# Sixteen halo tokens in layer 0's experts: a second row group in the far expert loop instead of a packed matmul block after it

## The chip, the cores and the metric

One Trainium2 chip, one program on all 8 cores. Cores 2b and 2b+1 share batch element b: each owns half of its 512 tokens and the two work without talking to each other. The metric is the device time in microseconds of the slowest core.

## The reference

Four layers, each a cross attention over a 154-token context and then a feed-forward block, on x of shape (4, 512, 128), all with residuals and layer norms. The change touches only layer 0's feed-forward block, a mixture of 8 experts of which each token uses its two best:

```python
def _L0_ffn_ref(x, wg1, bg1, wg2, w_in, w_out):      # E = 8 experts, hidden 256, K = 2
    xt = x.reshape(-1, d)
    g = jax.nn.gelu(xt @ wg1 + bg1, approximate=False)
    probs = jax.nn.softmax(g @ wg2, axis=-1)
    top_vals, top_idx = jax.lax.top_k(probs, K)
    gates = jnp.zeros_like(probs).at[jnp.arange(n)[:, None], top_idx].set(top_vals)
    h = jax.nn.gelu(jnp.einsum('nd,edh->enh', xt, w_in), approximate=False)
    o = jnp.einsum('enh,ehd->end', h, w_out)
    return jnp.einsum('ne,end->nd', gates, o)
...
    x = x + _L0_ffn_ref(_layernorm(x, axis=-1), ...)
```

Layer 1's feed-forward block has a convolution over three neighbouring tokens. A core therefore needs a few tokens of the other half up to that point: the halo.

## The kernel before

A core works on two slots of tokens. NEAR (slot 1) has 256 tokens, two row groups of 128. FAR (slot 0) has 128 tokens and the 16 halo tokens (HR = 16), so `rows(FAR)` is (128, 16) and its transposed tiles have 144 columns (`COLS`).

Each engine has one stream of instructions in an order written out by hand. TensorE (PE) fills PSUM banks of two rings of four: ring A (`act_bank`) is emptied by ScalarE (ACT), ring V (`dve_bank`) by VectorE (DVE). `open_a` and `open_v` make PE wait until the fill four places earlier has been released; `wait_a` waits for ScalarE to have handled one named fill. All matmuls named here are float32, and each appears in the trace as two instructions. `keep_warm` issues matmuls with no use of their own.

Layer 0's feed-forward block is `l0_ffn`, run for FAR and then for NEAR:

- PE transposes the normed tokens (`norm_t`), ScalarE copies them to `XT`, PE makes the gate hidden layer, ScalarE its Gelu into `GT`, PE the logits (`l0_logits`).
- `up(e)` issues two `expert_up` matmuls (weights stationary, 144 or 256 token columns moving), ScalarE's `hidden` puts their Gelu into a tile, and `expert_down` multiplies the hidden tile (stationary, tokens as its columns) by the two halves of `w_out` (128 moving columns). The order on PE is `up(e+1)`, something from `beside(e)`, then `expert_down(e)`.
- VectorE's `expert_sums` adds each expert's product, times the gate column, to `X` (L1651). The gates come from `l0_gates`: a chain of small VectorE operations with one operation on GpSimd (POOL) in it, `gate_exps` (L1439).

In FAR, `expert_down` and `expert_sums` handle only the first 128 tokens. The halo's part:

- The 144-column hidden tiles of all 16 (expert, half) pairs are kept (`HTF`). After the loop `halo_down` takes the last 32 columns of each (16 to 31 of these are the halo) and runs 16 matmuls of 32 stationary columns, placed by `tile_position` at four column positions: expert 4·half+j writes to PSUM partitions 32j on.
- The halo's gates have to lie on the same partitions: ScalarE writes the halo's `GT` columns eight times over (L1076, a second Gelu beside L1074), so that the logits and gates of tile 1 exist on all 128 partitions, and `halo_gate_columns` picks from them (L1657, L1658).
- `halo_experts` weighs the two halves (L1663, L1664), `halo_sum` on PE folds the four partition groups into one with the constant `tok32`, and L1668 adds the result to the halo rows of `X`. `halo_sum` stands in NEAR's `l0_ffn` after `up(0)`.

VectorE's order around it: `l0_gates(FAR)`, `expert_sums(FAR)`, `halo_experts`, `layer_norm(FAR)`, `l0_gates(NEAR)`, `expert_sums(NEAR)`. Beside NEAR's experts the next attention layer begins: PE transposes the new FAR norm (before `expert_down(1)`), projects queries (before 2), and makes `natural_scores` and `halo_scores` (before 4 and later). VectorE's `queries(FAR)` stands ahead of expert 2 and `halo_queries` (L1786, writes `QHX`, which `halo_scores` waits for) ahead of expert 3.

Of the kernel before, what the change touches and what calls it, by code (L numbers as in the profile page):

```python
# [36 lines left out]
ALU = mybir.AluOpType  # L37
# [39 lines left out]
def columns(fields):  # L77
# [8 lines left out]

PACKS = dict(
    ident=[("ident", P)],
    consts=[("blk", P), ("ind8", RB), ("tok16", HR), ("tok32", HR), ("rsel", P), ("ind16", H), ("jind", H), ("jrem", H), ("ind4", J), ("desc", NE)],
    ctx=[("CT", C), ("CT4", J * W), ("CN", D), ("CL", D), ("EM", 2)],  # L90
    **{f"l0_{i}": ([("wg1", 32), ("wg2", NE), ("bg1", 1)] if i == 0 else []) + [(f"w_in{i}", (b - a) * HID0), (f"w_out{i}", (b - a) * 2 * D)]
       for i, (a, b) in enumerate(L0_CHUNKS)},
# [14 lines left out]
def constants():  # L107

    p = np.arange(P)[:, None]
    q = np.arange(P)[None]  # L110
    h = np.arange(H)[None]
    parts = dict(
        ident=p == q,
        blk=p // E8 == q // E8,
        rsel=(q % W == p) & (p < CR),
        ind16=p // E8 == h,
        jind=p // W == h % J,
        jrem=(p // W == h % J) & (p % W < CR),
        ind8=p // RL == np.arange(RB)[None],
        tok16=p % HR == np.arange(HR)[None],  # L120
        tok32=p % W == HR + np.arange(HR)[None],
        ind4=p // W == np.arange(J)[None],
        desc=NE - np.arange(NE)[None] + 0 * p,
    )
    return {k: v.astype(np.float32) for k, v in parts.items()}


def build(nc, t, out):
    ctx = ExitStack()
    with ctx:  # L130
# [78 lines left out]
        shared = sb("probs_or_hidden", [P, 2 * (J + 1) * 2 * P])  # L209
        PT = [shared[:, i * (J + 1) * 2 * P:(i + 1) * (J + 1) * 2 * P] for i in range(2)]  # L210
        HT = shared[:, 0:NHT * 2 * P].rearrange("p (n c) -> p n c", n=NHT)
        HTF = shared[:, 0:2 * NE * COLS[FAR]].rearrange("p (n c) -> p n c", n=2 * NE)
        UT = two("UT", [P, 2 * P])
        ATT = slots("ATT", [P, 2, D])
        AT = slots("AT", [P, 2 * P], tile=columns_of)
# [3 lines left out]
        PNL = two("PNL", [CR, 2 * P])  # L219
        GT = two("GT", [32, 2 * P])  # L220
        GATE = slots("GATE", [P, 2, NE])
        halo_gates = sb("halo_gates", [P, 2, J])
        halo_gate = sb("halo_gate", [P, 2])

        XR = two("XR", [P, 2, D])
        halo_part = XR[FAR]
        XQ = two("XQ", [P, 2, D], BF16)
        XQT = two("XQT", [P, 2 * P], BF16)
        SB_ = two("SB", [P, 2 * P])
# [64 lines left out]
        x_added = [sem(f"x_added{s}") for s in range(len(COLS))]  # L294
        l0_shift = sem("l0_shift")
        l0_shifted, l0_exps = sem("l0_shifted"), sem("l0_exps")
        halo_gated = sem("halo_gated")
        kn_ready, kh_ready, kbn_ready, kb_ready = (sem(n) for n in ("kn_ready", "kh_ready", "kbn_ready", "kb_ready"))
        kms_ready, krt_ready = sem("kms_ready"), sem("krt_ready")
        qsq_ready = sem("qsq_ready")  # L300
# [47 lines left out]
        def spread(i, half):  # L348
# [4 lines left out]
            return (SPREAD[i].rearrange("p e (h r) -> p e h r", h=H)[:, e],  # L353
                    ATT2[:, i, :].rearrange("p (e h o) -> p e h o", e=E8, o=1)[:, e].broadcast_to(shape),
                    w["ind8"].rearrange("p (x o r) -> p x o r", x=1, o=1).broadcast_to(shape))

        def hidden_of(n, n_cols):

            return HTF[:, n, :] if n < 2 * NE else HT[:, n % NHT, 0:n_cols]

        a_no, v_no = {}, {}

# [18 lines left out]
        def _(pe):  # L381
# [87 lines left out]
            def expert_down(n, wts, s):  # L469
                wait_a("hidden", n + len(wts) - 1)  # L470
                b = open_v("down", n)
                for i in range(1 if s == FAR else len(rows(s))):
                    for m, wt in enumerate(wts):
                        last = mm(b[:, i * D:(i + 1) * D], tile(hidden_of(n + m, COLS[s]), i), wt, start=m == 0, stop=m == len(wts) - 1)
                last.then_inc(dve_filled, 1)

            def halo_down():

                b = open_v("halo_down")
                for half in range(2):  # L480
                    for m in range(2):
                        for j in range(J):
                            e = half * J + j
                            h = HTF[:, 2 * e + m, COLS[FAR] - W:COLS[FAR]]
                            last = mm(b[W * j:W * j + W, half * D:(half + 1) * D], h, w_out[e][:, m * D:(m + 1) * D], start=m == 0, stop=m == 1, tile_position=(0, W * j))
                last.then_inc(dve_filled, 1)

            def halo_sum():

                pe.wait_ge(halo_gated, 1)  # L490
                b = open_v("halo_sum")
                mm(b[0:HR, 0:D], w["tok32"], halo_part[:, 1, :]).then_inc(dve_filled, 1)

            def weight_sums():

# [4 lines left out]
            def l0_ffn(s, beside):  # L500
                norm_t(1, s)
                wait_a("XT", 1, s)
                wait_loaded(pe, "l0_0")
                b = open_a("GT", s)
                mm(b[0:32, 0:COLS[s]], w["wg1"], XT[s][:, 0:COLS[s]]).then_inc(act_filled, 1)
                base = s * 2 * NE

                def up(e):
                    for i, (a, _) in enumerate(L0_CHUNKS):
                        if s == 0 and e == a:  # L510
                            wait_loaded(pe, f"l0_{i}")
                    for k in range(2):
                        expert_up(base + 2 * e + k, s, w_in[e][:, k * P:(k + 1) * P])

                up(0)
                if s == NEAR:
                    halo_sum()
                wait_a("GT", s)
                b = open_v("l0_logits", s)
                mm(b[:, 0:NE], GT[s][:, 0:P], w["wg2"])  # L520
                mm(b[:, NE:2 * NE], GT[s][:, P:2 * P], w["wg2"]).then_inc(dve_filled, 1)
                for e in range(NE):
                    if e + 1 < NE:
                        up(e + 1)
                    beside(e)
                    expert_down(base + 2 * e, [w_out[e][:, k * D:(k + 1) * D] for k in range(2)], s)
                if s == FAR:
                    halo_down()


            def kv_products(a):
# [492 lines left out]
        def _(act):  # L1024
# [34 lines left out]

            def hidden(n, n_cols, bias=None):  # L1060
                b = bank("hidden", n)
                o, i = hidden_of(n, n_cols), b[:, 0:n_cols]
                ins = act.activation(o, i, ACT.Gelu) if bias is None else act.activation(o, i, ACT.Gelu, bias=bias)  # L1063
                ins.then_inc(act_free, 1)

            def l0_ffn(s, beside):
                norm_t(1, s)
                b = bank("GT", s)
                if s == 0:
                    wait_loaded(act, "l0_0")  # L1070
                if s == NEAR:
                    act.activation(GT[s][:], b[0:32, 0:2 * P], ACT.Gelu, bias=w["bg1"]).then_inc(act_free, 1)
                else:
                    act.activation(GT[s][:, 0:P], b[0:32, 0:P], ACT.Gelu, bias=w["bg1"])  # L1074
                    halo = b[0:32, P:P + HR].rearrange("p (o t) -> p o t", o=1).broadcast_to([32, P // HR, HR])
                    act.activation(GT[s][:, P:2 * P].rearrange("p (o t) -> p o t", t=HR), halo, ACT.Gelu, bias=w["bg1"]).then_inc(act_free, 1)  # L1076
                for k in range(2):
                    hidden(s * 2 * NE + k, COLS[s])
                for e in range(NE):
                    if e + 1 < NE:  # L1080
                        for k in range(2):
                            hidden(s * 2 * NE + 2 * (e + 1) + k, COLS[s])
                    beside(e)
# [427 lines left out]
        def _(dve):  # L1511
# [117 lines left out]
            def l0_gates(s):  # L1629
                L, M = lg[s], gm[s]  # L1630
                b = bank("l0_logits", s)
                free(cp(L[:, 0], b[:, 0:2 * NE].rearrange("p (t e) -> p t e", e=NE)))
                freed()
                link(red(M[:, 0, :], L[:, 0], AX, ALU.max))
                tt(L[:, 5], L[:, 0], over(M[:, 0, :], NE), ALU.subtract).then_inc(l0_shifted, 1)
# [10 lines left out]
            def expert_sums(s, base, per, beside=lambda e: None):  # L1646
                for e in range(NE):
                    beside(e)
                    b = bank("down", base + per * e)
                    for i, k in ((0, P),) if s == FAR else enumerate(rows(s)):  # L1650
                        last = stt(X[s][0:k, i, :], b[0:k, i * D:(i + 1) * D], GATE[s][0:k, i, e:e + 1], X[s][0:k, i, :], ALU.mult, ALU.add)  # L1651
                    free(last)
                    freed()

            def halo_gate_columns():

                link(tt(halo_gates[:], GATE[FAR][:, 1, :].rearrange("p (x j) -> p x j", j=J), w["ind4"].rearrange("p (o j) -> p o j", o=1).broadcast_to([P, 2, J]), ALU.mult))  # L1657
                link(red(halo_gate[:], halo_gates[:], AX, ALU.add))  # L1658

            def halo_experts():  # L1660

                b = bank("halo_down")
                link(ts(halo_part[:, 0, :], b[:, 0:D], halo_gate[:, 0:1], None, ALU.mult))  # L1663
                free(stt(halo_part[:, 1, :], b[:, D:2 * D], halo_gate[:, 1:2], halo_part[:, 0, :], ALU.mult, ALU.add))  # L1664
                freed()
                dve.sem_inc(halo_gated, 1)
                b = bank("halo_sum")
                free(tt(X[FAR][0:HR, 1, :], X[FAR][0:HR, 1, :], b[0:HR, 0:D], ALU.add))  # L1668
                freed()

            def weight_means():

# [440 lines left out]


            def beside_l0_far(e):
                if e == 1:
                    halo_gate_columns()
                if e == 2:
                    weight_means()

# [36 lines left out]
            keys1()  # L2157
            l0_gates(FAR)
            expert_sums(FAR, 0, 2, beside_l0_far)
            halo_experts()  # L2160
            layer_norm(FAR)
            l0_gates(NEAR)
            expert_sums(NEAR, 2 * NE, 2, beside_l0_near)
# [98 lines left out]
```

## Time and profile before

| | |
|---|---|
| median of 2 runs | 173.3 us (173.18 to 173.43) |
| the profiled execution's own time | 172.4 us |
| its span, slowest core (7) | 170.6 us |
| spans of the eight cores | 169.2 to 170.6 us |
| granted TensorE clock, all cores | 1.000 |
| PE / PE weight load busy | 160.6 / 130.0 us |
| DVE / ACT / POOL busy | 124.4 / 88.5 / 59.8 us |

The span runs from the first to the last instruction of the core; the program's time is 1.8 us longer. Times below are microseconds from the span's start on core 7.

### The profile page before, as it was taken

The numbers are of one execution on the slowest core, as the hardware profiler recorded it, in microseconds if no ns is written. First come the engines' busy times: TensorE is split into PE (matmuls) and PEld (weight loads), VectorE is DVE, ScalarE is ACT, GpSimd is POOL, SyncE is SP. The second block draws the span as 40 slices with busy tenths as digits, with TensorE's granted clock in tenths as the row PEclk, the third lists the DMA queues.
The fourth block names the chain that finished last, engine by engine and source line by source line (L and its number), as shares of the span: only waits on it lengthen the run. The fifth ranks groups of instructions, "written<-read, shape, count | busy, mean of one in ns | idle before, by whom it ended". The sixth has DMA issues, their size and how long they took to land.

```text
span 170.6 us, 3783 instructions; the slowest of 8 cores (169.2 to 170.6 us)
## 1 busy us (share of the span) xinstructions
PE 160.6 (94%) x1332; PEld 130.0 (76%) x1332; DVE 124.4 (73%) x464; ACT 88.5 (52%) x241; POOL 59.8 (35%) x105
## 2 busy tenths in 40 slices
PE   6799999899899999999999999999999898999994
PEld 6676788588678875565677898979988796776993
DVE  6558776367978788975657996779568799835782
ACT  3068655243233651067546676339046764877581
POOL 8601189339910896012001000310426625301340
PEclk9999999999999999999999999999999999999999
DMA  4999970000000000000000000000000000000001
GB/s 79 258 301 348 393 254 1 4 0 0 0 0 6 0 0 0 4 0 4 0 0 0 6 0 0 19 0 15 0 2 4 0 6 0 0 0 4 0 4 31
DMA packets 2962, 7.43 MB, mean 44 GB/s; under 512 B 368, under 2 KB 1664, under 8 KB 2816
## 3 DMA queue, kind: packets, MB, share of 16 engines
q1 hardware_dynamic: 2768, 7.12, 13.1%
q8 instruction: 11, 0.18, 0.4%
q10 hardware_dynamic: 176, 0.07, 0.2%
q14 instruction: 7, 0.06, 0.1%
HBM read 6.93 MB, written 0.13 MB: 41 GB/s over the span
## 4 chain that ended last, share of the span: by engine, by line
PE 69%; DVE 14%; ACT 5%; POOL 4%; issue 3%; DMA 3%; POOLq 1%; SPq 0%; DVEq 0%
PE act_bank L406 34%; PE dve_bank L406 25%; PE act_bank L410 8%; DMA X<-in_x 3%; PE dve_bank L410 2%; DVE CV L1876 2%; POOL lg L1439 2%; POOL rstd L1365 2%; DVE stats L1557 1%; DVE za L1889 1%; DVE XN L1578 1%; DVE X L1651 1%; DVE mv L1562 1%; ACT XT L1039 1%; ACT QS L1039 1%
## 5 line engine op out<-in xcount | busy, mean ns | idle before, releaser
L406 PE MATMUL act_bank<-ones_row 128*128 128x128 f32 x304 | 42.1, 289 | 1.4 <-POOL mv L1454 1.4
L1365 POOL TENSOR_TENSOR rstd<-mv,mhalf 128x1 f32<-128x1 f32 (+2 forms) x21 | 13.2, 630 | 78.4 <-DVE mv L1562 78.4
L406 PEld LDWEIGHTS act_bank<-ones_row 128*128 128x128 f32 x304 | 39.1, 203 | 1.8 <-POOL mv L1454 1.4
L406 PE MATMUL act_bank<-XT,pack_l 128*128 128x144 f32 (+4 forms) x92 | 19.0, 329 | 1.2 <-ACT XT L1039 1.2
L1126 ACT ACTIVATE probs_or_hidden<-act_bank 128x512 f32<-128x512 f32 (+4 forms) x36 | 15.0, 474 | 5.8 <-PE act_bank L406 5.7
L1063 ACT ACTIVATE probs_or_hidden<-act_bank 128x144 f32<-128x144 f32 (+1 forms) x32 | 10.3, 336 | 14.2 <-PE act_bank L406 13.8
L1780 DVE TENSOR_REDUCE QN<-dve_bank 128x3 f32<-128x462 f32 (+1 forms) x30 | 15.6, 574 | 1.9 <-PE dve_bank L406 1.8
L1651 DVE SCALAR_TENSOR_TENSOR X<-dve_bank,GATE,X 128x128 f32<-128x128 f32 x40 | 13.2, 347 | 3.5 <-PE dve_bank L406 2.7
L406 PEld LDWEIGHTS act_bank<-XT,pack_l 128*128 128x128 f32 (+1 forms) x92 | 13.2, 187 | 3.2 <-ACT XT L1039 1.8
L406 PE MATMUL dve_bank<-pack_l,probs_or_hidden 128*128 128x128 f32 (+1 forms) x128 | 14.8, 279 | 0.2 <-ACT KS L1039 0.2
L1039 ACT ACTIVATE XT<-act_bank 128x128 f32<-128x128 f32 (+2 forms) x14 | 4.2, 302 | 19.3 <-PE act_bank L410 19.2
L406 PEld LDWEIGHTS dve_bank<-pack_l,probs_or_hidden 128*128 128x128 f32 (+1 forms) x128 | 13.1, 171 | 0.8 <-issue 0.4
L406 PE MATMUL act_bank<-QS,KBM 128*128 128x128 f32 (+2 forms) x64 | 13.2, 313 | 0.4 <-ACT QS L1039 0.2
L406 PEld LDWEIGHTS act_bank<-QS,KBM 128*128 128x128 f32 x64 | 10.6, 197 | 1.7 <-ACT QS L1039 0.8
L406 PE MATMUL dve_bank<-KBN,QTC 128*128 128x462 f32 (+1 forms) x30 | 11.3, 449 | 0.1
L1578 DVE TENSOR_SCALAR XN<-X,mv,rstd 128x128 f32<-128x128 f32 (+1 forms) x24 | 7.5, 339 | 5.4 <-POOL rstd L1365 5.2
L1385 POOL TENSOR_TENSOR KBM<-KS,pack_consts 128x512 fp32r<-128x512 f32 x8 | 8.3, 1039 | 5.4 <-DVE GATE L2007 4.6
L1802 DVE RECIPROCAL r<-dve_bank 128x4 f32<-128x4 f32 (+2 forms) x20 | 3.2, 178 | 8.4 <-PE dve_bank L410 7.9
L1039 ACT ACTIVATE UT<-act_bank 128x128 f32<-128x128 f32 (+2 forms) x16 | 4.9, 307 | 6.5 <-PE act_bank L406 6.4
L406 PE MATMUL act_bank<-probs_or_hidden,VA 128*32 128x128 f32 (+2 forms) x128 | 7.8, 315 | 0.2 <-ACT probs_or_hidden L1126 0.2
L1107 ACT ACT_TABLE_LOAD x6 | 7.7, 1283 | 0.1
L1557 DVE BATCH_NORM_STATS2 stats<-X 128x6 f32<-128x128 f32 (+1 forms) x24 | 6.1, 282 | 2.2 <-DMA X<-in_x 1.7
(301 smaller groups left out, 345.8 us busy)
## 6 DMA issues: line engine op xcount, KB each, us to landing
pack_l<-in_l SPq DMA_DIRECT2D x2, 768.0 KB, 11.7
pack_l2f<-in_l2f SPq DMA_DIRECT2D x1, 1024.0 KB, 16.0
pack_l<-in_l SPq DMA_DIRECT2D x1, 648.0 KB, 13.2
pack_l<-in_l SPq DMA_DIRECT2D x1, 640.0 KB, 17.1
pack_l<-in_l SPq DMA_DIRECT2D x1, 532.5 KB, 8.2
pack_l1f<-in_l1f SPq DMA_DIRECT2D x1, 512.0 KB, 6.6
rows<-in_rows SPq DMA_DIRECT2D x1, 460.0 KB, 12.8
pack_l<-in_l SPq DMA_DIRECT2D x1, 392.0 KB, 8.8
```

Source lines behind the costliest of these rows:

```text
L406: return pe.matmul(o, lhs, rhs, start=start, stop=stop, **k)
L410: return pe.matmul(o, i, (ident if id_ is None else id_)[0:k, 0:k], start=True, stop=True, is_transpose=True)
L1039: act.activation(dst, src(b), ACT.Copy).then_inc(act_free, 1)
L1063: ins = act.activation(o, i, ACT.Gelu) if bias is None else act.activation(o, i, ACT.Gelu, bias=bias)
L1107: act.activation(spare[:, n_ready[0]:n_ready[0] + 1], spare[:, 0:1], func)
L1126: act.activation(PT[g % 2][:, j0 * n:j0 * n + m], b[:, 0:m], ACT.Exp).then_inc(act_free, 1)
L1365: pool.tensor_tensor(rstd[:, n, 0:k], mv[:, n, 0:k, 1], mhalf[:, 0:k], ALU.pow).then_inc(norm_rstd, 1)
L1385: pool.tensor_tensor(KBM[a][:, g], KS[:, g, 0:P].rearrange("p (o c) -> p o c", o=1).broadcast_to([P, J, P]), o1.broadcast_to([P, J, P]), A ...
L1557: last = dve.bn_stats(stats[0:k, stats_at(n) + i, 0:6], srcs(i, k))
L1578: last = ts(XN[s][0:k, i, :], X[s][0:k, i, :], mean(n, i, k), rstd[0:k, n, i:i + 1], ALU.subtract, ALU.mult)
L1651: last = stt(X[s][0:k, i, :], b[0:k, i * D:(i + 1) * D], GATE[s][0:k, i, e:e + 1], X[s][0:k, i, :], ALU.mult, ALU.add)
L1780: free(red(QN[s][0:k, i, c * CH:c * CH + n, 3 * E8], b[0:k, 0:n * C].rearrange("p (h c) -> p h c", c=C), AX, ALU.max, negate=True))
```

## The change

`expert_down` and `expert_sums` take both row groups of FAR, so that each of the 8 experts has, after its two 128-column matmuls, two more with 16 stationary columns, and VectorE a second, 16-partition multiply-add with the halo's own gate column. `halo_down`, `halo_sum`, `halo_gate_columns`, `halo_experts`, the semaphore between them and the constant `tok32` go. The hidden tiles of FAR use the same eight places in turn as NEAR's. The Gelu of the gate layer is one operation of 144 columns, and the halo's logits come out on 16 partitions alone.

```diff
             def expert_down(n, wts, s):
                 wait_a("hidden", n + len(wts) - 1)
                 b = open_v("down", n)
-                for i in range(1 if s == FAR else len(rows(s))):
+                for i, k in enumerate(rows(s)):
                     for m, wt in enumerate(wts):
-                        last = mm(b[:, i * D:(i + 1) * D], tile(hidden_of(n + m, COLS[s]), i), wt, start=m == 0, stop=m == len(wts) - 1)
+                        last = mm(b[0:k, i * D:(i + 1) * D], tile(HT[:, (n + m) % NHT, :], i, k), wt, start=m == 0, stop=m == len(wts) - 1)
                 last.then_inc(dve_filled, 1)
-
-            def halo_down():
...
-            def halo_sum():
...
                 up(0)
-                if s == NEAR:
-                    halo_sum()
                 wait_a("GT", s)
                 b = open_v("l0_logits", s)
-                mm(b[:, 0:NE], GT[s][:, 0:P], w["wg2"])
-                mm(b[:, NE:2 * NE], GT[s][:, P:2 * P], w["wg2"]).then_inc(dve_filled, 1)
+                for i, k in enumerate(rows(s)):
+                    last = mm(b[0:k, i * NE:(i + 1) * NE], GT[s][:, i * P:i * P + k], w["wg2"])
+                last.then_inc(dve_filled, 1)
...
-                if s == FAR:
-                    halo_down()
...
-                if s == NEAR:
-                    act.activation(GT[s][:], b[0:32, 0:2 * P], ACT.Gelu, bias=w["bg1"]).then_inc(act_free, 1)
-                else:
-                    act.activation(GT[s][:, 0:P], b[0:32, 0:P], ACT.Gelu, bias=w["bg1"])
-                    halo = b[0:32, P:P + HR].rearrange("p (o t) -> p o t", o=1).broadcast_to([32, P // HR, HR])
-                    act.activation(GT[s][:, P:2 * P].rearrange("p (o t) -> p o t", t=HR), halo, ACT.Gelu, bias=w["bg1"]).then_inc(act_free, 1)
+                act.activation(GT[s][:, 0:COLS[s]], b[0:32, 0:COLS[s]], ACT.Gelu, bias=w["bg1"]).then_inc(act_free, 1)
...
             def l0_gates(s):
-                free(cp(L[:, 0], b[:, 0:2 * NE].rearrange("p (t e) -> p t e", e=NE)))
+                for k, i0, i1 in parts(s):
+                    last = cp(L[0:k, 0, i0:i1], b[0:k, i0 * NE:i1 * NE].rearrange("p (t e) -> p t e", e=NE))
+                free(last)
...
             def expert_sums(s, base, per, beside=lambda e: None):
-                    for i, k in ((0, P),) if s == FAR else enumerate(rows(s)):
+                    for i, k in enumerate(rows(s)):
                         last = stt(X[s][0:k, i, :], b[0:k, i * D:(i + 1) * D], GATE[s][0:k, i, e:e + 1], X[s][0:k, i, :], ALU.mult, ALU.add)
-            def halo_gate_columns():
...
-            def halo_experts():
...
             expert_sums(FAR, 0, 2, beside_l0_far)
-            halo_experts()
             layer_norm(FAR)
```

## Rows read from the trace of the kernel before

**Rows 1.** The page: engines' busy time, and the granted clock in 40 slices.
```profile
PE 160.6 (94%) x1332; PEld 130.0 (76%) x1332; DVE 124.4 (73%) x464; ACT 88.5 (52%) x241; POOL 59.8 (35%) x105
...
PEclk9999999999999999999999999999999999999999
```

**Rows 2.** The chain that ended last, stretch 26 to 47: start, us, what.
```profile
34.11 0.34 PE dve_bank L406 x2
...
34.47 0.29 DVE X L1668
...
37.54 2.91 POOL lg L1439
...
44.89 0.79 DVE QHX L1786
...
45.73 1.33 PE dve_bank L406 x10
```

**Rows 3.** Waits of PE, whole span: us in total, times, longest.
```profile
PE dve_bank L406 <- DVE QHX L1786: 0.7, 1, 0.7
```

**Rows 4.** Busy time by stretch: its length, then PE, PEld, DVE, ACT, POOL.
```profile
34.36:45.00 10.64, 10.64 (x67) 8.86 (x66) 8.13 (x37) 4.47 (x13) 8.16 (x9) 1.00 0.00 0
45.00:45.73 0.73, 0.01 (x1) 0.01 (x1) 0.73 (x2) 0.00 (x0) 0.73 (x2) 1.00 0.00 0
45.73:94.65 48.92, 48.51 (x407) 34.54 (x408) 36.97 (x138) 22.86 (x54) 14.89 (x20) 1.00 0.00 1
```

**Rows 5.** Timeline of PE, FAR's expert loop: start, us, instructions (x4 is two matmuls).
```profile
26.44 0.68 PE L406 MATMUL dve_bank<-pack_l,probs_or_hidden 128*128 128x128 f32 x4 [0.17 <-ACT KS L1039]
...
27.45 0.61 PE L406 MATMUL dve_bank<-pack_l,probs_or_hidden 128*128 128x128 f32 x4
27.89 0.66 PE L406 MATMUL act_bank<-XT,pack_l 128*128 128x144 f32 x4
28.39 0.61 PE L406 MATMUL dve_bank<-pack_l,probs_or_hidden 128*128 128x128 f32 x4
...
31.52 0.44 PE L410 MATMUL act_bank<-pack_ident,XN 128*128 128x128 f32 x2
```

**Rows 6.** PE's single instructions around the 16-token query projection.
```profile
39.85 0.27 PE L406 MATMUL dve_bank<-pack_l,XT 128*128 128x128 f32 x1
39.96 0.28 PE L406 MATMUL dve_bank<-pack_l,XT 128*128 128x128 f32 x1
40.16 0.28 PE L406 MATMUL dve_bank<-pack_l,XT 128*16 128x128 f32 x1
40.28 0.27 PE L406 MATMUL dve_bank<-pack_l,XT 128*16 128x128 f32 x1
40.48 0.39 PE L406 MATMUL act_bank<-XT,pack_l 128*128 128x144 f32 x1
```

**Rows 7.** PE from the last expert instruction of FAR on: it and `halo_down`'s 32.
```profile
30.30 1.29 PE L406 MATMUL dve_bank<-pack_l,probs_or_hidden 128*128 128x128 f32 x33
```

**Rows 8.** PE's last instruction ahead of `halo_sum`, and the first one behind it.
```profile
33.73 0.38 PE L406 MATMUL act_bank<-XT,pack_l 128*128 128x256 f32 x1
34.36 0.27 PE L406 MATMUL dve_bank<-pack_l,GT 32*128 32x8 f32 x1
```

**Rows 9.** Timeline of ACT: the second Gelu into `GT`, and FAR's last expert's Gelus.
```profile
19.56 0.34 ACT L1076 ACTIVATE GT<-act_bank,pack_l 32x128 f32<-32x128 f32 x1
...
29.28 0.54 ACT L1063 ACTIVATE probs_or_hidden<-act_bank 128x144 f32<-128x144 f32 x2 [0.40 <-PE act_bank L406]
```

**Rows 10.** Timeline of DVE: expert sums of FAR (first, last), gates and sums of NEAR.
```profile
25.94 0.35 DVE L1651 SCALAR_TENSOR_TENSOR X<-dve_bank,GATE,X 128x128 f32<-128x128 f32 x1
...
30.69 0.35 DVE L1651 SCALAR_TENSOR_TENSOR X<-dve_bank,GATE,X 128x128 f32<-128x128 f32 x1 [0.30 <-PE dve_bank L406]
...
36.89 0.15 DVE L1632 COPY lg<-dve_bank 128x16 f32<-128x16 f32 x1
...
44.25 0.61 DVE L1651 SCALAR_TENSOR_TENSOR X<-dve_bank,GATE,X 128x128 f32<-128x128 f32 x2
```

More of the change, by code:

```diff
@@ L88 @@
     ident=[("ident", P)],
-    consts=[("blk", P), ("ind8", RB), ("tok16", HR), ("tok32", HR), ("rsel", P), ("ind16", H), ("jind", H), ("jrem", H), ("ind4", J), ("desc", NE)],
+    consts=[("blk", P), ("ind8", RB), ("tok16", HR), ("rsel", P), ("ind16", H), ("jind", H), ("jrem", H), ("ind4", J), ("desc", NE)],
     ctx=[("CT", C), ("CT4", J * W), ("CN", D), ("CL", D), ("EM", 2)],
@@ L120, in constants @@
         tok16=p % HR == np.arange(HR)[None],
-        tok32=p % W == HR + np.arange(HR)[None],
         ind4=p // W == np.arange(J)[None],
@@ L211, in build @@
         HT = shared[:, 0:NHT * 2 * P].rearrange("p (n c) -> p n c", n=NHT)
-        HTF = shared[:, 0:2 * NE * COLS[FAR]].rearrange("p (n c) -> p n c", n=2 * NE)
         UT = two("UT", [P, 2 * P])
@@ L221, in build @@
         GATE = slots("GATE", [P, 2, NE])
-        halo_gates = sb("halo_gates", [P, 2, J])
-        halo_gate = sb("halo_gate", [P, 2])
         XR = two("XR", [P, 2, D])
-        halo_part = XR[FAR]
         XQ = two("XQ", [P, 2, D], BF16)
@@ L296, in build @@
         l0_shifted, l0_exps = sem("l0_shifted"), sem("l0_exps")
-        halo_gated = sem("halo_gated")
         kn_ready, kh_ready, kbn_ready, kb_ready = (sem(n) for n in ("kn_ready", "kh_ready", "kbn_ready", "kb_ready"))
@@ L355, in spread @@
                     w["ind8"].rearrange("p (x o r) -> p x o r", x=1, o=1).broadcast_to(shape))
-        def hidden_of(n, n_cols):
-            return HTF[:, n, :] if n < 2 * NE else HT[:, n % NHT, 0:n_cols]
         a_no, v_no = {}, {}
@@ L471, in expert_down @@
                 b = open_v("down", n)
-                for i in range(1 if s == FAR else len(rows(s))):
+                for i, k in enumerate(rows(s)):
                     for m, wt in enumerate(wts):
-                        last = mm(b[:, i * D:(i + 1) * D], tile(hidden_of(n + m, COLS[s]), i), wt, start=m == 0, stop=m == len(wts) - 1)
+                        last = mm(b[0:k, i * D:(i + 1) * D], tile(HT[:, (n + m) % NHT, :], i, k), wt, start=m == 0, stop=m == len(wts) - 1)
                 last.then_inc(dve_filled, 1)
-            def halo_down():
[L479 to L486, printed above, removed]
-            def halo_sum():
-                pe.wait_ge(halo_gated, 1)
-                b = open_v("halo_sum")
-                mm(b[0:HR, 0:D], w["tok32"], halo_part[:, 1, :]).then_inc(dve_filled, 1)
             def weight_sums():
@@ L1061, in hidden @@
                 b = bank("hidden", n)
-                o, i = hidden_of(n, n_cols), b[:, 0:n_cols]
+                o, i = HT[:, n % NHT, 0:n_cols], b[:, 0:n_cols]
                 ins = act.activation(o, i, ACT.Gelu) if bias is None else act.activation(o, i, ACT.Gelu, bias=bias)
@@ L1653, in expert_sums @@
                     freed()
-            def halo_gate_columns():
-                link(tt(halo_gates[:], GATE[FAR][:, 1, :].rearrange("p (x j) -> p x j", j=J), w["ind4"].rearrange("p (o j) -> p o j", o=1).broadcast_to([P, 2, J]), ALU.mult))
-                link(red(halo_gate[:], halo_gates[:], AX, ALU.add))
-            def halo_experts():
[L1662 to L1669, printed above, removed]
             def weight_means():
@@ L2115, in beside_l0_far @@
             def beside_l0_far(e):
-                if e == 1:
-                    halo_gate_columns()
                 if e == 2:
```

## The prediction, made before the changed kernel ran

> **What bounds the kernel now.** I read first the page's busy times: TensorE is busy 94% of the span at the full granted clock (2.4 GHz level throughout) [rows 1]. Matmul busy time alone doesn't prove a bound, so I read the chain that ended last. The reader is to see which engine's work it runs over around the change: through FAR's expert loop it is PE; at `halo_sum` it leaves PE for VectorE (L1668), goes on through the layer norm, NEAR's gates with GpSimd's 2.91 us power operation and the first expert sums, and comes back to PE at 45.73, when `QHX` is there [rows 2]. Then PE's waits and the stretches: PE waits only 0.73 us for `QHX`, from 45.00 on [rows 3, 4]; from 34.36 to 45.00 it is busy without a break, and from 45.73 to 94.65 it is so again, 48.51 of 48.92 us [rows 4].
>
> So two tracks run side by side from the end of FAR's loop to 45.73: VectorE's, which ends last, and PE's own, which ends 0.73 us earlier. What PE loses up to 45.00 costs the kernel nothing for 0.73 us, and everything beyond; what VectorE's track gains is worth at most 0.73 us. From 45.73 on a delay of PE has no pause to go into, and passes to the end.
>
> **The change, part by part.** First PE's track.
>
> Added: for each of 8 experts two matmuls with 16 stationary columns, four instructions. FAR's loop is PE's now: `down` and `up` follow each other at 0.44 and 0.50 us for four instructions, 0.11 each with 128 moving columns [rows 5]. The query projection of the halo is of the same form (float32, 16 stationary columns, 128 moving) between full-width neighbours. Its starts are the key reading: 39.85 to 39.96 is 0.11, the step into the 16-column tile (39.96 to 40.16) is 0.20, inside it 0.12, and the step out (40.28 to 40.48) again 0.20 [rows 6]. So a narrow tile is as long as a wide one, and each change of width costs 0.09 more. `halo_sum` repeats it: from the instruction before it to the one behind are 0.63 us [rows 8]. Four instructions in one excursion then take 0.20 + 3 x 0.12 + 0.20, less the 0.11 that the step would have taken anyhow: 0.65 us per expert, 8 x 0.65 = 5.20 us.
>
> The Trainium skill, "TensorEngine Tiling (Array Packing)", Key Properties, says that a change of tiling mode, unlike a change of tile, drains TensorE; the row agrees with 0.09 us each way, and by that rule the toll falls once per excursion however many matmuls it holds, which speaks against eight excursions where there was one.
>
> Bounds of this price: below, no toll, 4 x 0.11 = 0.44 us per expert, 3.52 us in all; above, the two matmuls of an expert each pay what the one in [rows 6] pays, 40.48 - 39.96 - 0.11 = 0.41, so 0.82 per expert and 6.56 us. I take 0.65, since the inner step of 0.12 is there to be read. Below even the lower bound lies a side-by-side price, rival C.
>
> Removed from PE: `halo_down`, from 30.30 + 0.11 = 30.41 to the transposes at 31.52, is 1.11 us for 32 instructions [rows 5, 7]. They are four abreast, 0.035 us each: this packing is what is given up. `halo_sum` takes 34.36 - 33.73 = 0.63, of which 0.22 are the 256-column instruction ahead and 0.09 a toll that the 32-row logits pay anyhow: 0.32 us [rows 8].
>
> Small waits of PE that a slower loop swallows: before `down(3)`, which needs the bank that VectorE's first sum (25.94 + 0.35) frees: its start at 26.44 has 0.17 us of wait, and I put 0.24 with the step behind it [rows 5, 10]; the wait for the Gelus of the last expert, done at 29.82, holds `down(7)` back by about 0.2 [rows 9]. The second Gelu into `GT` ends at 19.90 and the logits start just behind it [rows 9]; with one operation fewer they could start 0.08 us earlier. Together 0.52.
>
> PE thus reaches the NEAR transposes 5.20 - 1.11 - 0.52 = 3.57 us later (35.09 for 31.52), the logits of NEAR 3.57 - 0.32 = 3.25 us later, and would reach `halo_scores` at 45.00 + 3.25 = 48.25.
>
> Now VectorE's track. In FAR's loop a second multiply-add makes the pair last 0.61 us where one lasts 0.35 [rows 10], so 0.26 more per expert; PE's loop now takes 0.50 + 0.44 + 0.65 = 1.59 us per expert, so all but the last pair lies beside PE's work. What else goes (L1657, L1658, L1663, L1664, L1668) and the second small copy of the logits (0.15 us at most) lie beside PE as well. The last sum before began 0.39 us after the last expert matmul's start (30.30 to 30.69) [rows 7, 10]. After: the last narrow instruction starts at 35.09 - 0.20 = 34.89, the sums run from 35.28 to 35.89, and the layer norm follows directly, where it followed L1668's end at 34.76 [rows 2]: 1.13 us later. The round trip over PE is gone, but what it waited for is only replaced by a longer loop. The NEAR logits are in their bank only at about 38.3 (3.25 after about 35.0, the four logits instructions from 34.36 on [rows 8]), later than VectorE gets there (36.89 + 1.13 = 38.02) [rows 10]. So the gates start about 1.4 us later, and `QHX` ends at 45.68 + 1.4 = 47.1. GpSimd's power operation is waited for as before, just later. That is 1.1 us ahead of PE: the wait of 0.73 us is gone, and PE's own order is the bound.
>
> Result: `halo_scores` starts at 48.25 for 45.73, **+2.5 us**, and all of it passes on. Ring V has two fills fewer, which shifts which bank is used and not how far PE may run ahead; the hidden tiles' eight places are written again only four experts later, behind a `down` that PE has finished in its own order; the load of `consts` loses 16 columns, hidden. I cost these at nothing; their cover is PE's unbroken work.
>
> The profiled span goes from 170.6 to 173.1, its own time from 172.4 to 174.9. The median shown, 173.3, lies 0.9 us above the profiled execution; the same step on it gives 175.8 us, 1.4% more. Two per cent (3.5 us) is about what a measurement of this kernel can tell from no change.
>
> **The rivals.**
>
> A, the forecast: 0.6 to 0.7 us per expert, +2.1 to +2.9, 175.8 us. Chance 0.70.
>
> B, no toll per width change (0.44 per expert): 1.68 us less, +0.8, 174.1 us. For it: the back-to-back steps of 0.11. Against it: 0.09 at each of the edges in [rows 6] and the surplus of [rows 8]. The Trainium skill, "TensorE: Matmul & The Clock Gate", Back-to-back issue gap, gives the isolated gap as moving columns over 2.4 plus 2.5 ns, whatever the stationary width; by that alone B would hold. Chance 0.10.
>
> C, the other side, faster than before: the narrow matmuls run abreast of their neighbours at `halo_down`'s 0.035 us an instruction [rows 7]. Then 4 x 0.035 = 0.14 per expert, 1.12 in all. PE would come to the NEAR logits 1.12 - 1.11 - 0.52 - 0.32 = 0.83 us earlier; the loss of the round trip lets VectorE's layer norm start over 2 us earlier, so PE bounds again, at 44.17 for 45.73: -1.6, 171.7 us. It decides where an expert costs less than (1.11 + 0.52 + 0.32 + 0.73)/8 = 0.34 us. Against it: the 16-column instructions of [rows 6] have no neighbours at other column positions and step at 0.12. Chance 0.03.
>
> D, each of an expert's two narrow matmuls pays its own toll (0.82 per expert): 6.56 in place of 5.20, +3.9, 177.2 us. Against it: `halo_down` changes stationary tiles 31 times at 0.035. Chance 0.08.
>
> E, VectorE's track stays the bound: the gates or sums of FAR cost over 1.1 us more than I count and hold NEAR's chain. Just at that point it gives the forecast's time, and 0.5 us beyond it 176.3. Chance 0.04.
>
> F, the delay is partly given back behind 45.73, in waits that the profile puts down to PE's busy time: half of it, +1.2, 174.5. Chance 0.05.
>
> **How the numbers follow.** The likeliest is A, 175.8. The range must take in B's and D's bounds, which are the ends of the unknown price: 174.0 to 177.3. Outside lies C. Slower by over 2% means above 176.8: D and the upper edge of A, 0.12. Faster by over 2% (below 169.8) is more than even C gives: 0.01. Within 2%: 0.87.
>
> **What would show it.** Steps of 0.20, 0.12, 0.12, 0.12, 0.20 around each expert's 128*16 group, 1.59 us per expert; no 128*32 group of 32 instructions; NEAR's transposes near 35.1; no wait on `QHX`, `halo_scores` at about 48.2 with VectorE done a microsecond before; PE busy some 3 us longer, and every later stage shifted by 2.5 us. The prediction is wrong if the steps at the edges are 0.11 (B) or there are more of them (D), if PE still waits for `QHX` (E), or if the shift shrinks behind 48 (F).

## The result, and the profile after

The changed kernel takes 174.8 us (median of 11 runs) against 173.4 us (median of 10). The ratio is 1.0129, 95% interval 1.0084 to 1.0174: 1.3% slower, inside the range forecast (174.0 to 177.3), a little under its 175.8. In some runs single cores had a lower granted clock and took longer; the ratio leaves out the runs that this slowed most, and every row, yardstick and least span below is of a core at clock 1.000. The rows after are of core 7, as those of before are.

The time of a run also holds something that the change doesn't touch: FAR's gate layer starts anywhere from 17.3 to 18.8 us, when the loads and the first layer norms are through. So I use a stretch inside the core as the yardstick: from the first gate matmul of FAR (the 128*32 row of 144 columns) to the first `halo_scores` matmul (the KTC, QHX row). It is the same within 0.02 us on all these cores of an execution. Before: 26.91 us (18.82 to 45.73 on core 7). After: 29.56 us. **The change adds 2.65 us there**, and what follows is as long as before to within 0.1 us. The busy time by stretch shows it, cut at NEAR's first transposes and at `halo_scores` (the columns are those of [rows 4]); first before:

```profile
18.82:31.52 12.70, 12.52 (x115) 10.73 (x115) 9.06 (x43) 5.76 (x21) 9.11 (x6) 1.00 0.46 163
31.52:45.73 14.21, 13.01 (x81) 9.98 (x77) 9.56 (x40) 5.92 (x16) 8.89 (x10) 1.00 0.01 1
45.73:170.60 124.87, 119.26 (x1054) 96.84 (x1054) 93.50 (x332) 67.64 (x180) 34.01 (x49) 1.00 0.01 4
```

and after:

```profile
18.09:34.88 16.79, 16.79 (x114) 12.68 (x114) 10.18 (x48) 5.69 (x20) 9.09 (x6) 1.00 0.44 143
34.88:47.65 12.77, 12.30 (x76) 9.91 (x75) 9.74 (x40) 5.61 (x16) 9.63 (x12) 1.00 0.01 1
47.65:172.60 124.95, 119.35 (x1056) 96.86 (x1055) 93.08 (x330) 68.02 (x181) 33.27 (x47) 1.00 0.01 4
```

FAR's loop is 4.09 us longer, the part after it 1.44 us shorter, and the remaining 125 us are unchanged (0.08 us more). PE is busy for the whole of the loop, 16.79 of 16.79 us.

The timeline of PE in the loop, after (compare [rows 5]); x8 is now the four matmuls of an expert, wide and narrow:

```profile
20.18 1.15 PE L396 MATMUL dve_bank<-pack_l,probs_or_hidden 128*128 128x128 f32 x8
21.26 0.76 PE L396 MATMUL act_bank<-XT,pack_l 128*128 128x144 f32 x4
21.86 1.15 PE L396 MATMUL dve_bank<-pack_l,probs_or_hidden 128*128 128x128 f32 x8
```

An expert takes 21.86 - 20.18 = 1.68 us where it took 0.94, and 1.59 was forecast. Single instructions show where the rest is:

```profile
20.52 0.27 PE L396 MATMUL dve_bank<-pack_l,probs_or_hidden 128*128 128x128 f32 x1
20.72 0.28 PE L396 MATMUL dve_bank<-pack_l,probs_or_hidden 128*16 128x128 f32 x1
21.06 0.27 PE L396 MATMUL dve_bank<-pack_l,probs_or_hidden 128*16 128x128 f32 x1
21.26 0.39 PE L396 MATMUL act_bank<-XT,pack_l 128*128 128x144 f32 x1
21.73 0.29 PE L396 MATMUL act_bank<-XT,pack_l 128*128 128x144 f32 x1
21.86 0.27 PE L396 MATMUL dve_bank<-pack_l,probs_or_hidden 128*128 128x128 f32 x1
```

The step in is 0.20, the four narrow ones stand from 20.72 to 21.06 (0.34 for three steps), the step out is 0.20, as forecast. But the four `up` instructions then need 0.47 from the first to the last where three steps of 0.12 are 0.37: the step behind the first wide instruction is 0.10 longer too. The weight loads of the same place show what goes with it (PEld is the loading of the stationary operand); the second line is the same place in a later run with 80 stationary columns (halo_as_80_columns, core 4), where nothing is lost:

```profile
21.26 0.54 PEld L396 LDWEIGHTS act_bank<-XT,pack_l 128*128 128x128 f32 x4 [0.21 <-issue]
...
20.21 0.54 PEld L396 LDWEIGHTS act_bank<-XT,pack_l 128*128 128x128 f32 x4
```

With 16 columns the first wide load starts at 21.26 with 0.21 us of idleness ahead of it, at the same moment as its matmul. With 80 columns it starts at 20.21, 0.11 us ahead of its matmul (20.32). So after the narrow group the loads have lost their lead, and the second wide matmul comes late too.

VectorE after, from FAR's last experts to `QHX` (compare [rows 10]):

```profile
33.88 0.60 DVE L1618 SCALAR_TENSOR_TENSOR X<-dve_bank,GATE,X 128x128 f32<-128x128 f32 x2 [1.08 <-PE dve_bank L396]
35.06 0.60 DVE L1618 SCALAR_TENSOR_TENSOR X<-dve_bank,GATE,X 128x128 f32<-128x128 f32 x2 [0.58 <-PE dve_bank L396]
35.69 0.48 DVE L1522 BATCH_NORM_STATS2 stats<-X 128x6 f32<-128x128 f32 x2
...
38.05 0.17 DVE L1598 COPY lg<-dve_bank 128x16 f32<-128x16 f32 x1 [0.17 <-PE dve_bank L396]
...
46.08 0.78 DVE L1737 TENSOR_TENSOR QHX<-QTC,pack_consts 128x256 fp32r<-128x256 f32 x1
```

It waits for PE over a microsecond per expert, its layer norm begins 0.81 us after PE's NEAR transposes (34.88) where it began 3.3 us after them before, and even then it has to wait for NEAR's logits at 38.05. `QHX` is ready at 46.86, 0.8 us before PE comes to it. PE's waits no longer name `QHX` ([rows 3]), and the chain that ended last stays on PE from 18.09 through the loop and up to `halo_scores` at 47.65, except for 0.39 us in which ScalarE copies NEAR's `XT` (three of its pieces):

```profile
18.09 1.12 PE act_bank L396 x6
...
35.36 0.39 ACT XT L1009
...
47.55 1.71 PE dve_bank L396 x14
```

### The profile page after: what moved, and what is told of

Read it like the earlier page. It is cut to its first block, busy times and chain, and to the rows that moved or that the text cites. A ratio compares the mean times of both kernels' runs of the same rounds, so it can differ in the third digit from the quotient of the medians.

```text
span 176.1 us, 3779 instructions; the slowest of 8 cores (171.9 to 176.1 us)
## 1 busy us (share of the span) xinstructions
PE 166.3 (94%) x1330; PEld 133.1 (76%) x1330; DVE 125.3 (71%) x468; ACT 88.9 (50%) x240; POOL 60.0 (34%) x105
## 4 chain that ended last, share of the span: by engine, by line
PE 78%; DVE 10%; ACT 4%; DMA 2%; issue 2%; POOL 2%; POOLq 0%; SPq 0%; DVEq 0%
PE act_bank L396 38%; PE dve_bank L396 29%; PE act_bank L400 8%; PE dve_bank L400 3%; DMA X<-in_x 2%; DVE CV L1827 2%; DVE za L1840 1%; POOL rstd L1330 1%; DVE XN L1543 1%; DVE stats L1522 1%; ACT XT L1009 1%; ACT QS L1009 1%; DVE mv L1527 1%; POOL pack_l L1383 1%; POOLq L129 0%
## 5 line engine op out<-in xcount | busy, mean ns | idle before, releaser
L396 PE MATMUL act_bank<-ones_row 128*128 128x128 f32 x304 | 41.6, 287 | 1.4 <-POOL mv L1419 1.4
L396 PEld LDWEIGHTS act_bank<-ones_row 128*128 128x128 f32 x304 | 38.6, 201 | 1.8 <-POOL mv L1419 1.4
L396 PE MATMUL act_bank<-XT,pack_l 128*128 128x144 f32 (+4 forms) x92 | 19.6, 335 | 1.2 <-ACT XT L1009 1.2
L1618 DVE SCALAR_TENSOR_TENSOR X<-dve_bank,GATE,X 128x128 f32<-128x128 f32 (+1 forms) x48 | 15.2, 343 | 7.3 <-PE dve_bank L396 6.5
L396 PE MATMUL dve_bank<-pack_l,probs_or_hidden 128*128 128x128 f32 (+1 forms) x128 | 18.0, 278 | 0.0
L396 PEld LDWEIGHTS dve_bank<-pack_l,probs_or_hidden 128*128 128x128 f32 (+1 forms) x128 | 14.8, 168 | 1.6 <-issue 0.2
L400 PE MATMUL act_bank<-pack_ident,XN 128*128 128x128 f32 (+1 forms) x20 | 5.3, 300 | 2.9 <-DVE XN L1543 2.6
```

What stands on the lines that cost most here:

```text
L396: return pe.matmul(o, lhs, rhs, start=start, stop=stop, **k)
L400: return pe.matmul(o, i, (ident if id_ is None else id_)[0:k, 0:k], start=True, stop=True, is_transpose=True)
```

## The experiments

Each is compared by the yardstick. "Least span" is the shortest span of a core in the profiled execution.

| kernel | yardstick, us | against before | least span |
|---|---|---|---|
| before | 26.91 | | 169.2 |
| after | 29.56 | +2.65 | 171.9 |
| halo_as_80_columns | 27.21 | +0.30 | 169.5 |
| halo_as_48_columns | 29.77 | +2.86 | 172.0 |
| halo_in_pairs | 28.57 | +1.66 | 170.8 |
| no_halo_sums | 29.56 | +2.65 | 171.9 |
| before_plus_4_matmuls | 26.91 | 0.00 | 169.1 |
| before_plus_8_matmuls | 27.63 | +0.72 | 169.9 |
| before_sum_first | 25.75 | -1.16 | 168.0 |
| before_sum_and_qhx_first | 25.67 | -1.24 | 168.0 |

**Width instead of work: halo_as_80_columns.** The changed kernel, with as many instructions, but 80 stationary columns in the halo's row group. Its halo rows get the products of other tokens.

```diff
-                        last = mm(b[0:k, ...], tile(HT[:, (n + m) % NHT, :], i, k), wt, ...)
+                        h = tile(HT[:, (n + m) % NHT, :], i, k) if k == P else HT[:, (n + m) % NHT, COLS[FAR] - 80:COLS[FAR]]
+                        last = mm(b[0:h.shape[1], ...], h, wt, ...)
```

The text on record speaks of a version with 128 columns, which didn't run; the figures expected are the 27.3 to 27.4 us and the 29.56 us that it names.

> As with 128 stationary columns, but with 80. Theory in the form that the width class changes (a width of over 64 columns is the full class, as the tile positions in use, 32 wide and 128 wide, suggest): as with 128 columns, yardstick 27.3 to 27.4 us. Rival (any stationary tile narrower than its neighbours pays): near 29.56 us.

Measured 27.21 us: 2.34 us of the 2.65 gone, with not one instruction fewer and wider ones in their place. PE's timeline (core 4):

```profile
19.43 1.05 PE L396 MATMUL dve_bank<-pack_l,probs_or_hidden 128*128 128x128 f32 x8
20.32 0.65 PE L396 MATMUL act_bank<-XT,pack_l 128*128 128x144 f32 x4
20.81 1.05 PE L396 MATMUL dve_bank<-pack_l,probs_or_hidden 128*128 128x128 f32 x8
```

1.38 us per expert: 0.94 and 0.44, four steps of 0.11. So the narrow matmuls cost 0.44 us per expert as work and 0.30 us as a change of width.

**halo_as_48_columns.** The same edit with 48.

> As halo_as_80_columns, with 48 stationary columns. Theory (width classes of 32, 64 and 128 columns, and a toll for each change of class): the toll is back, yardstick near 29.5 us. Rival (only the narrowest class pays, or a toll in proportion to the width that is missing): 27.2 or somewhere near 28.5 us.

The toll is back, 29.77 us, even a little above the 16 columns (the first step inside the group is 0.15, with 16 columns it was 0.12). Per expert (core 6) 1.70 us:

```profile
19.43 1.18 PE L396 MATMUL dve_bank<-pack_l,probs_or_hidden 128*128 128x128 f32 x8
20.54 0.76 PE L396 MATMUL act_bank<-XT,pack_l 128*128 128x144 f32 x4
21.13 1.18 PE L396 MATMUL dve_bank<-pack_l,probs_or_hidden 128*128 128x128 f32 x8
```

It isn't in proportion to the missing columns: 48 pay as 16 do, 80 pay nothing. The Trainium skill, "TensorEngine Tiling (Array Packing)", Key Properties, says that a change of tiling mode drains TensorE, and its Performance Considerations put the column modes at up to 64 and up to 32 stationary columns. These runs agree with a boundary at 64: 80 columns are free, 48 and 16 pay. That the toll is such a drain would fit the loads that have lost their lead; no row shows the drain itself. No matmul of the row group was given a tile position in the code; between 80 and 48 only the width differs.

**Fewer excursions: halo_in_pairs.** After each odd expert the narrow matmuls and the sums of two experts together.

```diff
+                if s == FAR and n // 2 % 2 == 1:
+                    e = n // 2
+                    for i, x in enumerate((e - 1, e)):
+                        for m in range(2):
+                            last = mm(b[0:HR, (i + 1) * D:(i + 2) * D], HT[:, (2 * x + m) % NHT, P:P + HR], w_out[x][:, m * D:(m + 1) * D], start=m == 0, stop=m == 1)
```

> The changed kernel with the halo products of two experts taken together after the odd one: as many narrow matmuls and as many sums, four excursions into the narrow width in place of eight. Theory: four excursions of 0.29 us go, 1.16 us, so the yardstick falls from 29.56 to about 28.4 and the kernel is 1.5 us above before (0.9%). Rival (price per instruction): 29.56 unchanged. Rival (VectorE): unchanged or longer, since the last expert then has three sums, 0.26 us more, at the head of VectorE's chain.

28.57 us: 0.99 us for four excursions fewer, 0.25 each on average where 0.29 was expected. The price per instruction as the only cost is out. The trace also shows where the rest is. Behind expert 6, whose excursion is gone, the last expert's wide matmuls have to wait for their Gelus again, as they did in the kernel before. The Gelus (two from 30.94) end at 31.48, and the matmul starts right behind, on core 5:

```profile
30.94 0.54 ACT L1040 ACTIVATE probs_or_hidden<-act_bank 128x144 f32<-128x144 f32 x2 [1.57 <-PE act_bank L396]
...
31.53 0.38 PE L396 MATMUL dve_bank<-pack_l,probs_or_hidden 128*128 128x128 f32 x1
```

The steps to this matmul and to the next are 0.21 each, where 0.11 is usual: 0.20 us lost without any change of width. So three excursions gave about 0.30 each, and the fourth only 0.10. The weight load of this matmul starts with it, at 31.53, and the step behind it is long, as behind the first wide matmul after a narrow group. So the third part of the toll is not tied to the width: a mere wait brings it too. The timed ratio to before was 1.011 (1.0026 to 1.0195).

**VectorE's share: no_halo_sums.** The changed kernel without the eight halo sums (the halo rows get no expert output).

```diff
-                    for i, k in enumerate(rows(s)):
+                    for i, k in ((0, P),) if s == FAR else enumerate(rows(s)):
```

> The changed kernel without VectorE's eight halo sums; the halo rows get no expert output. Theory (TensorE's own order is the bound): the yardstick stays at 29.56 us and the kernel 2.6 us above before, though VectorE has 2.1 us less to do; only the moment at which QHX is ready comes some 0.26 us earlier. Rival (VectorE's second sums are what the change costs): up to 2.1 us less.

29.56 us, unchanged, with 2 us less work for VectorE. (The timed ratio to before was 1.0195, 1.0064 to 1.0325, from four runs: too wide to add anything.) One detail was expected wrongly: `QHX` doesn't start earlier either. VectorE gets to NEAR's logits earlier and waits there longer (core 2):

```profile
37.30 0.17 DVE L1598 COPY lg<-dve_bank 128x16 f32<-128x16 f32 x1 [0.42 <-PE dve_bank L396]
```

0.42 us where it was 0.17: since the change VectorE's chain hangs on PE's order too. From the start of FAR's gate layer to `QHX` it is 27.99 us in both (46.08 - 18.09 and 45.33 - 17.34).

**The slack: before_plus_4_matmuls and before_plus_8_matmuls.** The kernel before with `keep_warm(4)`, or 8, ahead of `natural_scores` at NEAR's expert 4.

> The kernel before with four idle float32 matmuls (eight instructions, 0.107 us each, 0.86 us) on TensorE ahead of NEAR's expert 4, just ahead of natural_scores. It measures the slack: if it is 1.06 us from start to start, the yardstick stays at 26.91; if it is the 0.73 us printed as idle, it goes to 27.04; if the chain of waits misled and TensorE was the bound, to 27.77.

> As before_plus_4_matmuls, with eight idle matmuls (sixteen instructions, 1.71 us). If four fitted into the slack and the slack is 1.06 us from start to start, 0.65 us are left over: yardstick 27.56. Rival (VectorE's chain moves along with TensorE's delay, so that the slack does not run out): 26.91.

Four cost nothing (26.91), though they are more than the 0.73 us of printed idleness. Eight cost 0.72. In the trace the added instructions step at 0.11 us and not at the 0.107 that was reckoned with: the last matmul ahead of `halo_scores`, counted from the start of the `up` ahead of them, stands 2.86 us behind it (42.45 to 45.31) where it stood 1.08 behind (43.55 to 44.63), so they took 1.78 us, and 1.78 - 0.72 = 1.06 us were free. These are the rows of core 6, the added matmuls and then `halo_scores` without a wait:

```profile
43.31 1.95 PE L406 MATMUL act_bank<-ones_row 128*128 128x128 f32 x16
...
45.31 0.37 PE L406 MATMUL dve_bank<-MN,ident_bf 128*128 128x462 bf16 x1
45.35 0.40 PE L406 MATMUL dve_bank<-KTC,QHX 128*128 128x154 f32 x1
```

**A better order for the kernel before: before_sum_first.** If VectorE's chain was last by a microsecond, the cure is to let its input come earlier, and not to remove the round trip by work on PE.

```diff
-                up(0)
                 if s == NEAR:
                     halo_sum()
+                up(0)
```

> The kernel before, with halo_sum ahead of NEAR's up(0) in place of behind it. Theory (before, VectorE's chain from L1668 to QHX set the end, with TensorE about 1.06 us ahead of it counted from start to start, since the 0.73 of idle time begins only where the last matmul's modelled end lies): L1668 starts about 1.0 us earlier and all of it arrives, the yardstick falls from 26.91 to about 25.9 us and the kernel gets 1.0 us faster (0.6%). Rival (the slack was 0.73 us, the idle time as it is printed): 0.7 us, 26.2. Rival (gates of NEAR wait for something else): nothing.

25.75 us, 1.16 us less; 1.0 was expected. PE's timeline and VectorE's, core 2:

```profile
30.99 0.62 PE L406 MATMUL act_bank<-XT,pack_l 128*32 128x256 f32 x2 [0.47 <-ACT XT L1039]
31.45 0.38 PE L406 MATMUL dve_bank<-XR,pack_consts 128*16 128x128 f32 x2
31.76 1.13 PE L406 MATMUL act_bank<-XT,pack_l 128*128 128x256 f32 x4
...
43.14 0.34 PE L406 MATMUL dve_bank<-KTC,QHX 128*128 128x154 f32 x1
```

```profile
31.87 0.28 DVE L1668 TENSOR_TENSOR X<-X,dve_bank 16x128 f32<-16x128 f32 x1 [0.84 <-PE dve_bank L406]
34.30 0.15 DVE L1632 COPY lg<-dve_bank 128x16 f32<-128x16 f32 x1
```

L1668 waits 0.84 us where it waited 2.0. NEAR's logits are taken up at 34.30, 16.91 us after this core's loop start (17.39), where it was 36.89 - 18.82 = 18.07 [rows 10]: the 1.16 us. And the matmuls of `halo_sum` stand directly behind the 32-column gate matmuls, at the narrow step of about 0.23 for 256 moving columns (30.99, then two instructions to 31.45), without a toll of their own in between. That is also why the gain can be more than the slack of 1.06 us: TensorE's own order got shorter as well, 1.83 us from the 32-column gate matmul to the logits (30.99 to 32.82) where it was 1.93 (32.43 to 34.36). The profiled execution took 171.07 us, against 172.4 us for the profiled one before. The medians taken together later are 174.1 us (6 runs) and 175.2 us before (17 runs), without an interval.

**before_sum_and_qhx_first**: in addition `halo_queries()` ahead of `queries(FAR)` in VectorE's order.

> As before_sum_first, and VectorE makes QHX ahead of the query copies and of expert 2's sum. Theory: TensorE's own order is then the bound, 0.1 us earlier still, yardstick about 25.75. Rival (the banks that the query copies hold back longer become the wait): no better than before_sum_first, or worse by up to 0.8 us.

25.67 us (25.75 expected): TensorE's order is the bound, `halo_scores` start 0.04 us behind the start of the matmul before them. But the least span is 168.0 in both, so at the end nothing is seen of the 0.08 us. Timed against before: 0.9978 (0.9922 to 1.0034), which doesn't resolve a gain of 0.7%. By yardstick and least span both orders beat before and after alike; by the timed rounds alone that isn't shown.

## Why the prediction was right, and which terms were off

The mechanism held: FAR's loop is PE's, the narrow matmuls pay for changing the width, VectorE's chain and the removed round trip drop out of the bound, and all that is left over passes to the end. The +2.5 us forecast is +2.65 by the yardstick; the timed ratio, 1.3% or 2.2 us (1.5 to 3.0), holds both. Two terms were mis-sized: the loop came out 0.52 us longer than forecast and the part behind it 0.39 us shorter. They largely cancelled, so that a total this close is in part luck.

**The price per expert**: forecast 0.65 us, measured 1.68 - 0.94 = 0.74. The prediction stopped reading at the first wide instruction. Its own [rows 6] end there, at 40.48; the next matmul starts 0.23 later, where 144 columns take 0.12:

```profile
40.71 0.29 PE L406 MATMUL act_bank<-XT,pack_l 128*128 128x144 f32 x1
```

With this third part the toll is 0.09 + 0.09 + 0.10 per excursion (0.30 by the whole expert, 1.68 - 1.38), and 2.34 us in all by the run with 80 columns, where the forecast's was 8 x (0.65 - 0.44) = 1.68. The loop became 4.09 us longer for 3.57 forecast.

The other terms of the loop add up right. What goes out of it (the packed block, the swallowed waits, the gate layer) was taken as 1.11 + 0.52 = 1.63 us. Seven prices of 0.74 and a last one of 0.64 (no `up` follows) are 5.82, and 5.82 - 4.09 = 1.73 went out. The difference is a saving that the forecast lacked: the logits, with a 16-column second half, take 0.45 us for 0.54.

**The slack**: forecast 0.73 us, in truth 1.06. I took the idle time as printed, which begins where the last matmul's modelled end lies (45.00). Successive matmuls start well before that end: after the change `halo_scores` start 0.04 us behind the start of their predecessor, before it they started 1.10 us behind. These are the two pairs, before and after:

```profile
44.63 0.37 PE L406 MATMUL dve_bank<-MN,ident_bf 128*128 128x462 bf16 x1
45.73 0.34 PE L406 MATMUL dve_bank<-KTC,QHX 128*128 128x154 f32 x1 [0.73 <-DVE QHX L1786]
...
47.61 0.37 PE L396 MATMUL dve_bank<-MN,ident_bf 128*128 128x462 bf16 x1
47.65 0.40 PE L396 MATMUL dve_bank<-KTC,QHX 128*128 128x154 f32 x1
```

The slack counted from start to start is 1.06, and the added matmuls measured the same 1.06. NEAR's part got 1.44 us shorter; forecast were 0.32 + 0.73 = 1.05. Of this the wait is 1.06 and `halo_sum` the 0.32 forecast; the remaining 0.06 is not explained.

**What was right by its own numbers**: the steps of 0.20, 0.12 and 0.20 around the narrow group; `halo_sum` off the path; the gates of NEAR waiting for their logits on VectorE (about 38.3 forecast; 38.05 on a core whose gate layer began 0.73 us earlier, so 38.8 on the forecast's scale, late by the loop's 0.52); no wait for `QHX`, ready 1.1 us early by forecast and 0.8 us in the trace; 125 us behind it unchanged.

**The rivals**: no toll (B, +0.8) is refuted by the steps of 0.20 and 0.23 and by the run with 80 columns, which has no toll and stands at +0.30 where the change stands at +2.65. D (a toll for each matmul) is refuted by the inner steps: 0.34 for three. The side-by-side price (C) is out by the same. E (VectorE) is out by no_halo_sums, F (given back later) by the last stretch, 124.87 and 124.95 us.

## What to carry to other kernels

Before moving small matmuls in between wide ones, count the changes of stationary width and not only the instructions: here eight trips into 16 columns cost 2.3 us, as much as five experts' narrow work. Measure slack from start to start of the waiting engine's instructions, or by adding idle work until the end moves. And when a round trip between two engines is the bound, first try to send it off earlier: one matmul moved ahead of two gained 1.16 us by the yardstick, removing the round trip lost 2.65.

## What the runs showed of the hardware

A float32 matmul of 128 moving columns was two instructions of 0.11 us, with 128, 80, 48 or 16 stationary columns alike; only the change between a width of 128 or 80 and one of 48 or 16 cost 0.3 us per trip. From 32 to 16 columns there was no toll (30.99 to 31.45 for two steps of 256 moving columns, in before_sum_first). A matmul of fewer rows between full ones costs time too: the 26-row transposes in FAR's loop before start at 24.75 and 25.18, and the 128-row ones around them at 24.49, 24.92 and 25.35, steps of 0.26 and 0.17. But the transpose of the gates in the kernel before, with 8 stationary columns between wide matmuls, pays none of it (steps of 0.11), and no run here tests why:

```profile
129.17 0.28 PE L406 MATMUL act_bank<-XT,pack_l2f 128*128 128x128 f32 x1
129.28 0.27 PE L410 MATMUL act_bank<-pack_ident,GATE 128*8 128x128 f32 x1
129.39 0.28 PE L406 MATMUL dve_bank<-pack_l2f,probs_or_hidden 128*128 128x128 f32 x1
```

In before_sum_and_qhx_first `QHX`, made at another moment, took VectorE 1.24 us where it took 0.78. No run tests why.
